# A graph layer and routed experts on one core: the first sixteen gathers read raw rows and are normalised where they land

## The chip, the cores and the metric

One core of a Trainium2 chip runs the kernel. The metric is device time in microseconds; the three timed runs of the kernel before give 2444.83, 2448.35 and 2450.25, median 2448.35.

## The reference, cut to what matters

x is 6250 nodes of 256 numbers, padded to 6272 (49 tiles of 128). There are 206,250 edges (src, dst, weight), sorted by dst. What is computed, in f32:

```
v   = layernorm(x)                                  # (x - mean) / sqrt(var + eps), per row
agg = segment_sum(v[src] * edge_weight, dst)        # the gather and the scatter-add
h   = agg + epsilon * v
h   = relu(layernorm(h @ w1.T + b1) * g1 + beta1)   # 256 -> 512
h   = relu(layernorm(h @ w2.T + b2) * g2 + beta2)   # 512 -> 256
x   = x + h
x   = x + moe(layernorm(x))    # 8 experts, the best two of each row, 256 -> 1024 -> 256, gelu
```

## The kernel before, in words

**The edge stream.** Edges are cut into 1612 steps of 128. A step gathers 128 rows of normalised nodes out of HBM by an indirect DMA that POOL issues (line 563, one row of 1 KB for each partition, into a ring of 16 buffers called `gathered`). DVE builds a 128x128 selection matrix out of the destinations and weights (line 875), and PE multiplies it into a window sum in PSUM (line 632). Sixteen steps make a window; then DVE adds the sum to the two node tiles that the window can touch (line 908, the ring `agg` of 8 tiles). Window i may touch only nodes from `low[i]` to `high[i]`, and 128 nodes from its first destination on.

**What is woven into it.** The order of each engine's program is written out when the kernel is built: `weave` takes the step function of an engine and inserts the work of node pairs (two dense layers and the routing, 25 pairs) and of expert tiles (103 of them) at step numbers that `Plan` sets. PE, DVE, ACT, POOL and SP each have their own such order, tied only by semaphores. The first pair stands at step 51, the first expert tile after step 130. POOL's order in the stream is the gathers plus one indirect DMA with add for each expert tile (line 588). Before gather n, when n is 16 or more and a multiple of 4, POOL waits for the products up to n - 12 (`s_partial`, line 562).

**The beginning.** SP loads, in this order: seven groups of seven node tiles of raw x (896 KB each, into `xn`), with the destinations and the next edge's destinations (806 KB each) and the constants (475.5 KB) behind group 0, and the sources and the weights (806 KB each) behind group 1. Then it stores each group, once it is normalised, into the scratch `normed_nodes`, and loads the parameters (lines 296 to 320). DVE takes each group's moments (`norm_group`, lines 790 and 793), ACT takes the square root (line 440), DVE makes the reciprocal and the shift (`scale_and_shift`, lines 799 and 800), and ACT rewrites the group in place (line 444); the last four tiles of the last group are DVE's (line 844). Between groups 2 and 3 DVE checks the order of the edges: a count of falls between neighbouring destinations (lines 807 and 808) and the bounds of each window's first destination (lines 816 to 825), with two small products on PE (lines 612 and 614) to spread and to sum over partitions. The result is a flag, `s_order`. If it were set, all engines would go through a slow path for unsorted edges; for these inputs it is not. Behind it DVE makes the per-window tables (lines 826 to 837).

**The gates ahead of the stream.** POOL waits for all seven stores of `normed_nodes`, for sources and weights, and for `s_order` (lines 545 to 548), and then begins with gather 0. DVE turns the destinations into the columns of the selection (lines 867 to 869), builds seven selections, and waits for every parameter (line 1123) before it goes on. ACT waits for every parameter too (line 446), and then multiplies the normalised nodes by epsilon (line 450, seven instructions); SP stores these as `own_terms` and, when they have landed, loads the experts' second weights, 8 MB, into the same SBUF (lines 324 to 332).

Of the kernel before, what the change touches and what calls it, by code (L numbers as in the profile page):

```python
# [6 lines left out]
P = 128  # L7
# [12 lines left out]
SHARED = 4  # L20
# [105 lines left out]
def gnn_moe(nc, x, src_cols, dst_cols, next_dst_cols, weight_cols, epsilon,  # L126
# [19 lines left out]
    with ExitStack() as ctx:  # L146
        def sb(name, shape, dt=F32):
            return ctx.enter_context(nc.sbuf_tensor(name, shape, dt))

        def sem(name):  # L150
            return ctx.enter_context(nc.semaphore(name))
# [6 lines left out]
        dst_sb, next_dst = flat[:, 0:ET].bitcast(I32), flat[:, ET:2 * ET].bitcast(I32)  # L158
        falls = flat[:, 2 * ET:3 * ET]
        assert 3 * ET <= W_RING * DC * FF  # L160
# [34 lines left out]
        for width in (GROUP * 6, GROUP * 2, NT, NT, W, W, 3 * W, W, W):  # L195
            views.append(early[:, at:at + width])
            at += width
        stats, moments, rstd, shift, first_f, at_f, ok, first_i, at_i = views
        first_i, at_i = first_i.bitcast(I32), at_i.bitcast(I32)
        fall_count, flag = sb("fall_count", [P, 1]), sb("flag", [P, 1])  # L200
# [45 lines left out]
        s_dst, s_const, s_edges, s_param, s_w2 = (sem(n) for n in (  # L246
            "destinations_loaded", "const_loaded", "edges_loaded", "parameters_loaded", "down_weights_loaded"))
        s_sqrt_in, s_sqrt, s_scaling, s_xn = (sem(n) for n in ("variance_ready", "deviation_ready", "scale_and_shift_ready", "normed_ready"))
        s_xn_stored = [sem(f"normed_stored{g}") for g in range(NG)]
        s_own, s_base_done, s_base_stored = sem("own_terms_scaled"), sem("own_terms_final"), sem("own_terms_stored")  # L250
        s_dstf, s_first, s_falls, s_fall_count, s_order, s_tables = (sem(n) for n in (
            "first_dst_float", "first_dst_spread", "falls_counted", "fall_count_ready", "order_known", "edge_tables_ready"))
# [42 lines left out]
        def _(sp):  # L295
# [3 lines left out]
            load_x(0)  # L299
            sp.dma_start(dst_sb, dst_cols).then_inc(s_dst, 16)  # L300
            sp.dma_start(next_dst, next_dst_cols).then_inc(s_dst, 16)
            sp.dma_start(const[:, :], consts).then_inc(s_const, 16)
            load_x(1)
            sp.dma_start(src_sb[:, :], src_cols).then_inc(s_edges, 16)
            sp.dma_start(wgt_sb[:, :], weight_cols).then_inc(s_edges, 16)
            for g in range(2, NG):
                load_x(g)
            sp.dma_start(eps_col, epsilon.to_broadcast([P, 1])).then_inc(s_param, 16)
# [9 lines left out]
            assert len(params) == PARAMS - 1  # L318
# [116 lines left out]
        def _(act):  # L435
            act.wait_ge(s_const, 16)
            for g in range(NG):
                of_group = slice(g * GROUP, (g + 1) * GROUP)
                act.wait_ge(s_sqrt_in, g + 1)
                nc.scalar.activation(rstd[:, of_group], moments[:, 1::2], ACT.Sqrt, bias=ln_eps).then_inc(s_sqrt, 1)  # L440
                act.wait_ge(s_scaling, g + 1)
                for t in range(g * GROUP, (g + 1) * GROUP - (SHARED if g == NG - 1 else 0)):
# [3 lines left out]
            act.wait_ge(s_param, 16 * PARAMS)  # L446
            for g in range(NG):
                act.wait_ge(s_xn_stored[g], 16)
                view = xn[:, g * GROUP * D:(g + 1) * GROUP * D]
                nc.scalar.activation(view, view, ACT.Copy, scale=eps_col).then_inc(s_own, 1)  # L450

# [88 lines left out]
        def _(pool):  # L540
# [66 lines left out]
        def _(pe):  # L607
# [5 lines left out]
            pe.wait_ge(s_falls, 1)  # L613
            nc.tensor.matmul(node[1][:, 0:1], ones, fall_count[:, :], start=True, stop=True).then_inc(s_fall_count, 1)
# [11 lines left out]
            def step(n):  # L626
                i = n // WINDOW
                if n % WINDOW == 0 and i >= 2:
                    pe.wait_ge(s_window, i - 1)
                pe.wait_ge(s_select, n + 1)  # L630
                pe.wait_ge(s_gather[n % RING], 16 * (n // RING + 1))
                nc.tensor.matmul(window[i % 2][:, 0:D], select[:, n % SELS, :], gathered[:, n % RING, :],  # L632
                                 start=(n % WINDOW == 0), stop=(n + 1 == edge_steps(i))).then_inc(s_partial, 1)
# [147 lines left out]
        def _(dve):  # L781
# [4 lines left out]
            def norm_group(g):  # L786
                dve.wait_ge(s_x[g], 16)
                for k in range(GROUP):
                    t = g * GROUP + k
                    ins = dve.bn_stats(stats[:, k * 6:k * 6 + 6], xn[:, t * D:(t + 1) * D])  # L790
                chain(ins)
                for k in range(GROUP):
                    ins = dve.bn_aggr(moments[:, 2 * k:2 * k + 2], stats[:, k * 6:k * 6 + 6])
                ins.then_inc(s_sqrt_in, 1)

            def scale_and_shift(g):
                of_group = slice(g * GROUP, (g + 1) * GROUP)
                dve.wait_ge(s_sqrt, g + 1)
                chain(dve.reciprocal(rstd[:, of_group], rstd[:, of_group]))
                dve.scalar_tensor_tensor(out=shift[:, of_group], in0=moments[:, 0::2], scalar=-1.0, in1=rstd[:, of_group],  # L800
                                         op0=ALU.mult, op1=ALU.mult).then_inc(s_scaling, 1)

            norm_group(0)
# [3 lines left out]
            chain(dve.tensor_tensor(falls, dst_sb, next_dst, ALU.is_gt))  # L807
            dve.tensor_reduce(fall_count[:, :], falls, AX_X, ALU.add).then_inc(s_falls, 1)
            scale_and_shift(0)
            norm_group(1)  # L810
            scale_and_shift(1)
            norm_group(2)
            scale_and_shift(2)
            dve.wait_ge(s_first, 1)
            dve.wait_ge(s_falls, 1)
# [3 lines left out]
            dve.scalar_tensor_tensor(out=ok[:, 2 * W:3 * W - 1], in0=first_f[:, 0:W - 1], scalar=float(P - 1), in1=first_f[:, 1:W], op0=ALU.add, op1=ALU.is_ge)  # L819
            chain(dve.memset(ok[:, 3 * W - 1:3 * W], 1.0))  # L820
            chain(dve.tensor_reduce(flag[:, :], ok[:, :], AX_X, ALU.add))
            dve.wait_ge(s_fall_count, 1)
            chain(dve.tensor_tensor(flag[:, :], flag[:, :], node[1][:, 0:1], ALU.subtract))
            chain(dve.tensor_scalar(flag[:, :], flag[:, :], 3.0 * W - 0.5, None, ALU.is_gt))
# [13 lines left out]
            for g in range(3, NG):  # L838
                norm_group(g)
                scale_and_shift(g)  # L840
            dve.wait_ge(s_scaling, NG)
            for t in range(NT - SHARED, NT):
                view = xn[:, t * D:(t + 1) * D]
                ins = dve.tensor_scalar(view, view, rstd[:, t:t + 1], shift[:, t:t + 1], ALU.mult, ALU.add)
            ins.then_inc(s_xn, 1)
            dve.wait_ge(s_edges, 32)
# [40 lines left out]
            def first_terms():  # L887
                yield 4
                dve.wait_ge(s_own, 2)
                dve.wait_ge(s_zero, 1)  # L890
                dve.tensor_copy(pad[:, D:D + 1], token_no[:, NT:NT + 1])
                dve.tensor_copy(agg[:, D:AGG * D], xn[:, 0:(AGG - 1) * D])
                chain(dve.tensor_copy(agg[:, 0:D], xn[:, (AGG - 1) * D:AGG * D]))
                dve.sem_inc(s_ring, 1)
# [228 lines left out]
            dve.wait_ge(s_param, 16 * PARAMS)  # L1123
# [9 lines left out]
PARAMS = 12  # L1133
# [60 lines left out]
```

## Time and profile before

| what | value |
|---|---|
| median of three runs | 2448.35 us |
| the profiled execution, its own time | 2442.78 us |
| its span, first to last instruction | 2441.0 us |
| mean granted TensorE clock | 0.916 of full speed |
| busy: PE, DVE, ACT, POOL | 83%, 53%, 27%, 70% |
| POOL's gathers: first begins, last begins | 54.5 us, 2240.9 us |
| HBM read and written | 426.62 MB, 95.33 MB |

The profile is one execution, on the same core. Times in it count from the first instruction. The execution took 1.78 us more than its span. A POOL DMA row is the time in which descriptors are made, not the transfer. SPq rows are SP's issues of DMAs.

### The profile page before, as it was taken

The page shows a single profiled execution, that of the slowest core. Times are in us where ns is not written, and L with a number is a line of the kernel's source. Part 1 is how long each engine was busy: PE and PEld are TensorE (multiplying, and loading weights), DVE is VectorE, ACT ScalarE, POOL GpSimd, SP SyncE. Part 2 cuts the span into 40 slices and gives each one's busy share as a digit, 9 for nine tenths or more (in the row PEclk, how much of TensorE's full clock was granted, in tenths as well). Part 3 has the DMA queues.
Part 4 walks back from the last instruction along what each step waited for, and adds up shares of the span by engine and source line. Part 5 has one row for each costly group of instructions (what it writes and reads, how often), then busy time and mean ns, then how long its engine had stood idle before and what let it go on. Part 6 is the DMA issues. An engine that isn't in the chain of part 4 may idle for free. (4 is left out here: it accounts for less than half of the span.)

```text
span 2441.0 us, 40943 instructions
## 1 busy us (share of the span) xinstructions
PE 2030.8 (83%) x9940; PEld 1613.6 (66%) x9940; DVE 1296.8 (53%) x4835; ACT 647.9 (27%) x1576; POOL 1712.6 (70%) x1728
## 2 busy tenths in 40 slices
PE   0777878788888889888889888888888988888897
PEld 0344445477767777676677677777776777776786
DVE  6355454566466456555566556556454566455411
ACT  4101002123223223222123223323323332223442
POOL 0777777777777777777777777777777777776122
PEclk9687777889999989999989989999899999989999
DMA  9954545556766766766666766776766666766473
GB/s 313 306 168 132 156 141 173 172 172 204 219 191 191 210 201 193 218 190 201 180 180 202 215 200 192 230 204 193 227 182 205 202 204 187 212 196 205 134 217 95
DMA packets 225483, 476.87 MB, mean 195 GB/s; under 512 B 42336, under 2 KB 140256, under 8 KB 219488
## 3 DMA queue, kind: packets, MB, share of 16 engines
q0 software_dynamic: 92592, 225.96, 34.8%
q1 hardware_dynamic: 132656, 248.23, 31.0%
q8 instruction: 92, 1.51, 0.3%
q14 instruction: 143, 1.17, 0.2%
HBM read 426.62 MB, written 95.33 MB: 214 GB/s over the span
## 5 line engine op out<-in xcount | busy, mean ns | idle before, releaser
L563 POOL DMA_INDIRECT gathered<-normed_nodes,src_sb x1612 | 1539.6, 955 | 544.2 <-issue 503.7
L632 PE MATMUL window<-gathered,select 128*128 128x256 f32 x3224 | 999.3, 428 | 275.7 <-DMA gathered<-normed_nodes,src_sb 246.8
L875 DVE TENSOR_SCALAR select<-const,rel_sb,wgt_sb 128x128 f32<-128x128 f32 x1612 | 546.2, 364 | 867.1 <-PE window L632 824.4
L632 PEld LDWEIGHTS window<-gathered,select 128*128 128x128 f32 x3224 | 611.5, 209 | 526.3 <-issue 296.8
L728 PEld LDWEIGHTS up<-xt,w_now 128*128 128x128 f32 x3296 | 414.8, 201 | 54.2 <-ACT xt L504 45.1
L728 PE MATMUL up<-xt,w_now 128*128 128x128 f32 x3296 | 426.7, 287 | 24.0 <-ACT xt L504 23.7
L739 PE MATMUL down_bank<-w_all,hid_t 128*128 x1648 | 401.3, 388 | 11.2 <-ACT hid_t L515 6.3
L739 PEld LDWEIGHTS down_bank<-w_all,hid_t 128*128 128x128 f32 x1648 | 314.4, 195 | 69.2 <-issue 29.1
L515 ACT ACTIVATE hid_t<-up,small 128x128 f32<-128x128 f32 x824 | 234.1, 369 | 303.5 <-PE up L728 286.5
L588 POOL DMA_INDIRECT out<-y_sb,goes_to x103 | 164.7, 1599 | 156.5 <-DVE y_sb L1117 128.1
L504 ACT ACTIVATE xt<-xt_bank,small 128x128 f32<-128x128 f32 x206 | 83.2, 454 | 426.7 <-issue 253.7
L454 ACT ACTIVATE n_rstd<-n_moments,const 128x2 f32<-128x2 f32 (+1 forms) x100 | 29.5, 295 | 396.5 <-DVE n_moments L928 364.1
L656 PE MATMUL node<-w_sb,h0t 128*128 128x512 f32 x196 | 104.4, 618 | 1.9 <-ACT h0t L460 1.9
L674 PE MATMUL node<-w_sb,act1t 128*128 128x256 f32 x392 | 102.3, 386 | 0.0
L1115 DVE TENSOR_TENSOR y_sb<-down_bank,bias 128x256 f32<-128x256 f32 x103 | 43.7, 424 | 106.6 <-PE down_bank L739 103.4
L515 ACT ACT_TABLE_LOAD x48 | 61.6, 1283 | 101.3 <-PE up L728 97.8
L674 PEld LDWEIGHTS node<-w_sb,act1t 128*128 128x128 f32 x392 | 76.6, 195 | 11.3 <-ACT act1t L468 0.3
L494 ACT COPY rows<-node 128x260 f32<-128x260 f32 x90 | 29.4, 379 | 183.4 <-PE node L708 183.0
L460 ACT COPY h0t<-node 128x512 f32<-128x512 f32 (+1 forms) x25 | 14.4, 577 | 235.3 <-PE node L649 235.3
L682 PE MATMUL node<-const,normed 128*128 128x128 f32 x98 | 22.9, 376 | 50.2 <-DVE normed L935 50.2
L468 ACT ACTIVATE act1t<-node,small 128x256 f32<-128x256 f32 (+1 forms) x100 | 50.2, 567 | 45.9 <-PE node L666 45.6
L454 ACT ACT_TABLE_LOAD x46 | 59.0, 1283 | 0.8
(164 smaller groups left out, 1352.9 us busy)
## 6 DMA issues: line engine op xcount, KB each, us to landing
w_now<-expert_w SPq DMA_DIRECT2D x103, 1024.0 KB, 6.7
expert_queues<-sorted_rows SPq DMA_DIRECT2D x360, 130.0 KB
gathered<-normed_nodes,src_sb POOLq DMA_INDIRECT x1612
x_in<-expert_queues SPq DMA_DIRECT2D x103, 130.0 KB, 4.8
bias<-expert_b SPq DMA_DIRECT2D x103, 128.0 KB, 5.2
sorted_rows<-rows SPq DMA_DIRECT2D x45, 260.0 KB
w_all<-expert_w SPq DMA_DIRECT2D x8, 1024.0 KB, 17.5
w_all<-x SPq DMA_DIRECT2D x7, 896.0 KB, 11.8
```

Source lines behind the costliest of these rows:

```text
L454: nc.scalar.activation(n_rstd[:, 0:m], n_moments[:, 1:2 * m:2], ACT.Sqrt, bias=ln_eps).then_inc(s_dev, 1)
L468: ins = nc.scalar.activation(act1t[:, c * m * P:(c + 1) * m * P], node[half][:, k * m * P:(k + 1) * m * P], ACT.Relu, bias=beta1_col[:, c: ...
L504: ins = nc.scalar.activation(xt[:, j % 2, c * P:(c + 1) * P], xt_bank[:, c * P:(c + 1) * P], ACT.Identity, bias=ln_b_col[:, col], scale=ln ...
L515: ins = nc.scalar.activation(hid_t[:, j % 2, at * P:(at + 1) * P], up_bank[half][:, n * P:(n + 1) * P], ACT.Gelu, bias=up_bias_col[:, bass ...
L563: pool.indirect_dma_start(gathered[:, n % RING, :], None, x_scratch, bass.IndirectOffsetOnAxis(ap=src_sb[:, n:n + 1], axis=0)).then_inc(s_ ...
L588: pool.indirect_dma_start(out, bass.IndirectOffsetOnAxis(ap=goes_to[:, j % X_RING:j % X_RING + 1], axis=0), y_sb[:, j % 2, :], None, compu ...
L632: nc.tensor.matmul(window[i % 2][:, 0:D], select[:, n % SELS, :], gathered[:, n % RING, :], start=(n % WINDOW == 0), stop=(n + 1 == edge_s ...
L656: ins = nc.tensor.matmul(node[1 - i][:, 0:HID], h0t[:, (i * DC + c) * P:(i * DC + c + 1) * P], w1_sb[:, c * HID:(c + 1) * HID], start=(c = ...
L674: ins = nc.tensor.matmul(node[0][:, i * D:(i + 1) * D], act1t[:, (c * m + i) * P:(c * m + i + 1) * P], w2_sb[:, c * D:(c + 1) * D], start= ...
L728: ins = nc.tensor.matmul(up_bank[half][:, n * P:(n + 1) * P], w1_now[:, of:of + P], xt[:, j % 2, c * P:(c + 1) * P], start=(c == 0), stop= ...
L739: ins = nc.tensor.matmul(down_bank[:, 0:D], hid_t[:, j % 2, c * P:(c + 1) * P], w, start=(c == 0), stop=(c == FC - 1))
L875: dve.tensor_scalar(select[:, n % SELS, :], iota, rel_sb[:, n:n + 1], wgt_sb[:, n:n + 1], ALU.is_equal, ALU.mult).then_inc(s_select, 1)
```

## The change

It does these things:

1. **Sixteen gathers out of raw x.** After the sources have landed (`s_src`), POOL issues gathers 0 to 15 out of `x` itself, ahead of its waits for the stores and for the order. In the stream `step(n)` does nothing for n below 16.
2. **They are normalised in their buffers.** DVE takes the moments of the 16 gathered tiles after the last group, ACT the root, DVE the reciprocal and shift, ACT rewrites the 16 tiles one by one; PE's first 16 steps wait for these (`s_raw`) in place of the gathers' own semaphores.
3. **The order check.** The falls and the second copy of the destinations are gone. In their place DVE reduces the destinations to each window's least and greatest for each partition (four reductions over 128x1612 in all, two of them over the last 12 columns), and compares these with the window's first destination. PE's sum comes behind the comparisons. The check and the tables stand behind all groups.
4. **The groups.** `norm_group(g)` now stands ahead of `scale_and_shift(g - 1)`, with two sets of statistics, and DVE normalises one tile of each group and three of the last.
5. **The loads.** Constants and sources come behind group 0, destinations behind group 6; the weights are loaded only ahead of the store of group 5.
6. **The gates.** DVE's wait for the parameters moves from before the stream to step 20 of it, ACT's to behind the epsilon products, which wait for epsilon alone. The first own terms are copied at step 10, not 4.

```
-            sp.dma_start(next_dst, next_dst_cols).then_inc(s_dst, 16)
...
+            sp.dma_start(src_sb[:, :], src_cols).then_inc(s_src, 16)
+            for g in range(1, NG):
+                load_x(g)
             sp.dma_start(dst_sb, dst_cols).then_inc(s_dst, 16)
...
             for g in range(NG):
-                sp.wait_ge(s_xn, g + 1 if g < NG - 1 else NG + 1)
+                if g == NG - 2:
+                    sp.dma_start(wgt_sb[:, :], weight_cols).then_inc(s_weights, 16)
+                sp.wait_ge(s_xn, g + 1)
+                sp.wait_ge(s_xn_too, g + 1)
...
# ScalarE
+            act.wait_ge(s_raw_var, 1)
+            nc.scalar.activation(raw_rstd[:, :], raw_moments[:, 1::2], ACT.Sqrt, bias=ln_eps).then_inc(s_raw_dev, 1)
+            act.wait_ge(s_raw_shift, 1)
+            for n in range(RAW):
+                nc.scalar.activation(gathered[:, n, :], gathered[:, n, :], ACT.Identity, bias=raw_shift[:, n:n + 1], scale=raw_rstd[:, n:n + 1]).then_inc(s_raw, 1)
+            act.wait_ge(s_eps, 16)
...
# GpSimd
+            pool.wait_ge(s_src, 16)
+            for n in range(RAW):
+                pool.indirect_dma_start(gathered[:, n, :], None, x,
+                                        bass.IndirectOffsetOnAxis(ap=src_sb[:, n:n + 1], axis=0)).then_inc(s_gather[n], 16)
             for g in range(NG):
                 pool.wait_ge(s_xn_stored[g], 16)
-            pool.wait_ge(s_edges, 32)
             pool.wait_ge(s_order, 1)
...
             def step(n):
+                if n < RAW:
+                    return
...
# VectorE
             norm_group(0)
+            for g in range(1, NG):
+                norm_group(g)
+                scale_and_shift(g - 1)
             dve.wait_ge(s_const, 16)
-            dve.wait_ge(s_dst, 32)
+            dve.wait_ge(s_dst, 16)
             dve.tensor_copy(first_f[0:1, :], dst_sb[0:1, 0::WINDOW]).then_inc(s_dstf, 1)
...
+            scale_and_shift(NG - 1)
+            for n in range(RAW):
+                dve.wait_ge(s_gather[n], 16)
+                ins = dve.bn_stats(raw_stats[:, n * 6:n * 6 + 6], gathered[:, n, :])
+            chain(ins)
+            for n in range(RAW):
+                ins = dve.bn_aggr(raw_moments[:, 2 * n:2 * n + 2], raw_stats[:, n * 6:n * 6 + 6])
+            ins.then_inc(s_raw_var, 1)
+            whole = (W - 1) * WINDOW
+            for k, op in enumerate((ALU.min, ALU.max)):
+                part = extremes[:, k * W:(k + 1) * W]
+                dve.tensor_reduce(part[:, 0:W - 1], dst_sb[:, 0:whole].rearrange("p (w n) -> p w n", n=WINDOW), AX_X, op)
+                ins = dve.tensor_reduce(part[:, W - 1:W], dst_sb[:, whole:ET], AX_X, op)
+            chain(ins)
+            dve.wait_ge(s_raw_dev, 1)
+            chain(dve.reciprocal(raw_rstd[:, :], raw_rstd[:, :]))
...
+            dve.tensor_tensor(ok[:, 2 * W:3 * W], extremes[:, 0:W], first_f[:, :], ALU.is_ge)
+            chain(dve.scalar_tensor_tensor(out=ok[:, 3 * W:4 * W], in0=extremes[:, W:2 * W], scalar=-float(P - 1), in1=first_f[:, :], op0=ALU.add, op1=ALU.is_le))
+            chain(dve.tensor_reduce(misfits[:, :], ok[:, :], AX_X, ALU.add))
+            dve.tensor_scalar(misfits[:, :], misfits[:, :], -1.0, 4.0 * W, ALU.mult, ALU.add).then_inc(s_misfits, 1)
+            dve.wait_ge(s_all_misfits, 1)
+            chain(dve.tensor_scalar(flag[:, :], node[1][:, 0:1], 0.5, None, ALU.is_lt))
```

## Rows read from the trace of the kernel before

**Rows 1.** The page: PE's busy time, then the costliest groups of the stream
```profile
PE 2030.8 (83%) x9940; PEld 1613.6 (66%) x9940; DVE 1296.8 (53%) x4835; ACT 647.9 (27%) x1576; POOL 1712.6 (70%) x1728
...
L563 POOL DMA_INDIRECT gathered<-normed_nodes,src_sb x1612 | 1539.6, 955 | 544.2 <-issue 503.7
L632 PE MATMUL window<-gathered,select 128*128 128x256 f32 x3224 | 999.3, 428 | 275.7 <-DMA gathered<-normed_nodes,src_sb 246.8
...
L588 POOL DMA_INDIRECT out<-y_sb,goes_to x103 | 164.7, 1599 | 156.5 <-DVE y_sb L1117 128.1
```

**Rows 2.** Waits of POOL: us in total, times, the longest
```profile
POOL gathered L563 <- issue: 503.7, 1479, 53.4
...
POOL gathered L563 <- PE window L632: 39.6, 130, 0.3
```

**Rows 3.** Line 563 alone: ns least, median, most; first and last start
```profile
L563 POOL DMA_INDIRECT gathered<-normed_nodes,src_sb x1612: 942/946/1482, 54.5 to 2240.9; - x180
```

**Rows 4.** Timeline, POOL and PE around step 16: start, length, us
```profile
71.54 0.95 POOL L563 DMA_INDIRECT gathered<-normed_nodes,src_sb  x1 [0.30 <-issue]
...
75.29 0.95 POOL L563 DMA_INDIRECT gathered<-normed_nodes,src_sb  x1 [0.30 <-PE window L632]
...
78.99 1.19 PE L632 MATMUL window<-gathered,select 128*128 128x256 f32 x2 [3.75 <-DMA gathered<-normed_nodes,src_sb]
```

**Rows 5.** Timeline of the beginning, all engines: start, length, us
```profile
13.49 1.83 DVE L808 TENSOR_REDUCE fall_count<-w_now 128x1 f32<-128x1612 f32 x1
...
15.38 0.59 PE L614 MATMUL node<-fall_count,const 128*128 128x1 f32 x2 [2.80 <-DVE fall_count L808]
...
20.66 2.39 DVE L790 BATCH_NORM_STATS2 hid_t<-w_all 128x6 f32<-128x256 f32 x7 [0.82 <-DMA w_all<-x]
...
24.34 0.26 DVE L816 COPY hid_t<-node 128x101 f32<-128x101 f32 x1
...
26.25 0.25 DVE L826 TENSOR_TENSOR hid_t<-hid_t,const 128x101 f32<-128x101 f32 x1
...
28.88 2.38 DVE L790 BATCH_NORM_STATS2 hid_t<-w_all 128x6 f32<-128x256 f32 x7
31.29 0.58 DVE L793 BATCH_NORM_AGGREGATE hid_t<-hid_t 128x2 f32<-128x6 f32 x7
...
32.23 0.20 DVE L799 RECIPROCAL hid_t<-hid_t 128x7 f32<-128x7 f32 x1 [0.37 <-ACT hid_t L440]
...
32.55 2.38 DVE L790 BATCH_NORM_STATS2 hid_t<-w_all 128x6 f32<-128x256 f32 x7
32.67 3.55 ACT L444 ACTIVATE w_all<-w_all,hid_t 128x256 f32<-128x256 f32 x7 [0.47 <-DVE hid_t L800]
...
45.30 1.38 DVE L844 TENSOR_SCALAR w_all<-w_all,hid_t 128x256 f32<-128x256 f32 x4
47.20 1.00 DVE L867 TENSOR_SCALAR w_now<-w_now 128x1612 int32<-128x1612 int32 x1 [0.52 <-issue]
...
50.57 1.89 DVE L875 TENSOR_SCALAR select<-const,rel_sb,wgt_sb 128x128 f32<-128x128 f32 x7
...
54.52 1.14 POOL L563 DMA_INDIRECT gathered<-normed_nodes,src_sb  x1 [53.45 <-issue]
...
58.95 11.87 ACT L450 ACTIVATE w_all<-w_all,small 128x1792 f32<-128x1792 f32 x7 [12.06 <-DMA token_no<-token_cols]
...
59.48 5.24 PE L632 MATMUL window<-gathered,select 128*128 128x256 f32 x12 [43.51 <-DMA gathered<-normed_nodes,src_sb]
...
63.27 0.35 DVE L875 TENSOR_SCALAR select<-const,rel_sb,wgt_sb 128x128 f32<-128x128 f32 x1 [0.51 <-PE window L632]
```

**Rows 6.** Stretches: length, busy by engine, PE clock, DMA share, GB/s
```profile
22.00:32.00 10.00, 0.00 (x0) 0.00 (x0) 8.97 (x48) 5.38 (x12) 0.00 (x0) 1.00 1.10 352
80.00:100.00 20.00, 14.49 (x37) 7.46 (x36) 7.40 (x21) 0.00 (x0) 15.11 (x16) 0.80 1.00 354
```

**Rows 7.** The page: POOL's DMA queue: packets, MB, share of 16 engines
```profile
q0 software_dynamic: 92592, 225.96, 34.8%
```

More of the change, by code:

```diff
@@ L19 @@
 GROUP = 7
-SHARED = 4
+SHARED = (1, 1, 1, 1, 1, 1, 3)
+RAW = 16
 ROUTED = 2
@@ L123, in __init__, with gnn_moe @@
                     after += TAIL_EVERY
-def gnn_moe(nc, x, src_cols, dst_cols, next_dst_cols, weight_cols, epsilon,
+def gnn_moe(nc, x, src_cols, dst_cols, weight_cols, epsilon,
             w1t, w2t, gnn_rows, g1t, beta1t, wr, br, ln_gt, ln_bt, expert_w1, expert_w2,
@@ L157, in gnn_moe @@
         flat = w1_now[:, :]
[L158 to L160 removed]
+        dst_sb = flat[:, 0:ET].bitcast(I32)
         src_sb, rel_sb, wgt_sb = sb("src_sb", [P, ET], I32), sb("rel_sb", [P, ET]), sb("wgt_sb", [P, ET])
@@ L194, in gnn_moe @@
         views = []
-        for width in (GROUP * 6, GROUP * 2, NT, NT, W, W, 3 * W, W, W):
+        for width in (2 * GROUP * 6, 2 * GROUP * 2, NT, NT, W, W, 4 * W, W, W, 2 * W, RAW * 6, RAW * 2, RAW, RAW):
             views.append(early[:, at:at + width])
             at += width
-        stats, moments, rstd, shift, first_f, at_f, ok, first_i, at_i = views
+        stats, moments, rstd, shift, first_f, at_f, ok, first_i, at_i, extremes, raw_stats, raw_moments, raw_rstd, raw_shift = views
+        assert at <= 2 * FF
         first_i, at_i = first_i.bitcast(I32), at_i.bitcast(I32)
-        fall_count, flag = sb("fall_count", [P, 1]), sb("flag", [P, 1])
+        misfits, flag = sb("misfits", [P, 1]), sb("flag", [P, 1])
         unordered = sb("unordered", [P, 1], I32)
@@ L299, in _ @@
             load_x(0)
+            sp.dma_start(const[:, :], consts).then_inc(s_const, 16)
+            sp.dma_start(src_sb[:, :], src_cols).then_inc(s_src, 16)
+            for g in range(1, NG):
+                load_x(g)
             sp.dma_start(dst_sb, dst_cols).then_inc(s_dst, 16)
-            sp.dma_start(next_dst, next_dst_cols).then_inc(s_dst, 16)
[L302 to L308, printed above, removed]
+            sp.dma_start(eps_col, epsilon.to_broadcast([P, 1])).then_inc(s_eps, 16)
             for g in range(NG):
-                sp.wait_ge(s_xn, g + 1 if g < NG - 1 else NG + 1)
+                if g == NG - 2:
+                    sp.dma_start(wgt_sb[:, :], weight_cols).then_inc(s_weights, 16)
+                sp.wait_ge(s_xn, g + 1)
+                sp.wait_ge(s_xn_too, g + 1)
                 sp.dma_start(tile_rows(x_scratch, g * GROUP, GROUP), group_view(g)).then_inc(s_xn_stored[g], 16)
@@ L437, in _ @@
             for g in range(NG):
-                of_group = slice(g * GROUP, (g + 1) * GROUP)
+                of_group, m = slice(g * GROUP, (g + 1) * GROUP), (g % 2) * 2 * GROUP
                 act.wait_ge(s_sqrt_in, g + 1)
-                nc.scalar.activation(rstd[:, of_group], moments[:, 1::2], ACT.Sqrt, bias=ln_eps).then_inc(s_sqrt, 1)
+                nc.scalar.activation(rstd[:, of_group], moments[:, m + 1:m + 2 * GROUP:2], ACT.Sqrt, bias=ln_eps).then_inc(s_sqrt, 1)
                 act.wait_ge(s_scaling, g + 1)
-                for t in range(g * GROUP, (g + 1) * GROUP - (SHARED if g == NG - 1 else 0)):
+                for t in range(g * GROUP, (g + 1) * GROUP - SHARED[g]):
                     view = xn[:, t * D:(t + 1) * D]
@@ L612, in _ @@
             nc.tensor.matmul(node[0][:, 0:W], ones[0:1, :], first_f[0:1, 0:W], start=True, stop=True).then_inc(s_first, 1)
-            pe.wait_ge(s_falls, 1)
-            nc.tensor.matmul(node[1][:, 0:1], ones, fall_count[:, :], start=True, stop=True).then_inc(s_fall_count, 1)
+            pe.wait_ge(s_misfits, 1)
+            nc.tensor.matmul(node[1][:, 0:1], ones, misfits[:, :], start=True, stop=True).then_inc(s_all_misfits, 1)
             pe.wait_ge(s_order, 1)
@@ L794, in norm_group @@
                 ins.then_inc(s_sqrt_in, 1)
             def scale_and_shift(g):
-                of_group = slice(g * GROUP, (g + 1) * GROUP)
+                of_group, m = slice(g * GROUP, (g + 1) * GROUP), (g % 2) * 2 * GROUP
                 dve.wait_ge(s_sqrt, g + 1)
                 chain(dve.reciprocal(rstd[:, of_group], rstd[:, of_group]))
-                dve.scalar_tensor_tensor(out=shift[:, of_group], in0=moments[:, 0::2], scalar=-1.0, in1=rstd[:, of_group],
+                dve.scalar_tensor_tensor(out=shift[:, of_group], in0=moments[:, m:m + 2 * GROUP:2], scalar=-1.0, in1=rstd[:, of_group],
@@ L801, in scale_and_shift @@
                                          op0=ALU.mult, op1=ALU.mult).then_inc(s_scaling, 1)
+                dve.wait_ge(s_scaling, g + 1)
+                for t in range((g + 1) * GROUP - SHARED[g], (g + 1) * GROUP):
+                    view = xn[:, t * D:(t + 1) * D]
+                    ins = dve.tensor_scalar(view, view, rstd[:, t:t + 1], shift[:, t:t + 1], ALU.mult, ALU.add)
+                ins.then_inc(s_xn_too, 1)
             norm_group(0)
+            for g in range(1, NG):
+                norm_group(g)
+                scale_and_shift(g - 1)
@@ L837, in _ @@
             dve.tensor_scalar(cols[:, W:2 * W], first_i[:, :], AGG - 1, 8, ALU.bitwise_and, ALU.logical_shift_left)
[L838 to L846, printed above, removed]
+            dve.wait_ge(s_weights, 16)
             dve.wait_ge(s_order, 1)
@@ L1130, in _ @@
                 dve.wait_ge(s_list, NQ)
-PARAMS = 12
+PARAMS = 11
 def kernel(**inputs):
```

53 lines of the change are left out of this document (24 added, 29 removed).

## The prediction

> **What bounds the kernel now.** I read the page first. It shows PE busy for 83% of the span, and yet PE waited 246.8 us at line 632 for gathers [rows 1]: the products of the stream wait for something slower. The reader should then look at POOL, which makes the gathers, with its view of waits. Its 544 us of idle time at line 563 are one wait of 53.4 us at the start and some 0.3 us ahead of each gather; the 130 gathers put down to PE (where the ring's wait stands) also never waited longer than 0.3 us [rows 2]. So between its first gather at 54.5 us and its last at 2240.9 us POOL was never held up by anybody [rows 3]. One gather takes 0.946 us and 0.30 us between, a pitch of 1.25 us. From gather 16 at 75.29 us [rows 4] the remaining 1595 pitches make 1994 of the 2166 us that passed until 2240.9. The 172 us left are the output DMAs in the stream: at 1.6 + 0.3 us [rows 1] they would be 90 of the 103, as many as stand ahead of the tail by the plan, within a few. The stream is POOL's own pace. The 200 us behind it (the last pairs and expert tiles) begin when the stream ends, whenever that is. The timeline of the beginning tells the rest: what must be over before gather 0 may start.
>
> So the question is one number: **when can POOL issue gather 16?** Before it is 75.29 us. Each microsecond that it comes earlier is one off the end, if nothing new holds POOL.
>
> **The new chain to gather 16.** It may not start before PE has done four steps; these need selections, and those are at the end of DVE's work. I follow DVE.
>
> 1. *The loads.* Before, group 2 of x was the eighth transfer, 6.54 MB with all ahead of it, and DVE got it at 20.66 us [rows 5]: 350 MB per ms from 2 us on. At 22 to 32 us the rate is 352 GB/s with the DMA engines full [rows 6]. I take 355. Sources (2.23 MB in the new order) land at 8.3 us by that sum, 10 with what is in flight beside them, so POOL issues the raw gathers from about 10 to 30 us. They are 2.1 MB, and POOL's queue moved 226 MB in 34.8% of 2441 us [rows 7], so 266 MB per ms of a full machine: 7.9 us of all DMA engines, taken from the loads and stores. Group 6 (7.74 MB) lands at 2 + 21.8 + 7.2 = 31.0 us, destinations at 34.1.
> 2. *The groups.* One group costs DVE 2.99 us for moments (28.88 to 31.87), 0.32 for reciprocal and shift (32.23 to 32.55), and a tile 0.345 (1.38 for four) [rows 5]. Together 3.7 us, with no wait for ACT any more, so that seven groups keep up with the loads. Moments of group 6 end at 34.0, scale of group 5 and its tile at 34.7, the first destinations 0.2 later, scale of group 6 and three tiles at 36.3.
> 3. *Moments of the gathered tiles.* 16 x 0.34 + 16 x 0.083 = 6.8 us [rows 5]: 43.1. Gather 15 is issued by 30 us. Under heavy stores a gather took up to 7.45 us from its start to its use (71.54 to 78.99) [rows 4], so it has landed by about 38; DVE reads it at 41.
> 4. *Extremes.* Two reductions of 1600 columns at the 1.83 us of line 808 [rows 5] and two small ones at 0.15: 3.9 us, 47.0. With reciprocal and shift 0.4: 47.4. ACT's root lies beside. ACT then rewrites 16 tiles at 3.55 / 7 = 0.51 us, done at 55.6, ahead of PE.
> 5. *The check.* Before, 1.91 us from line 816 to line 826 (24.34 to 26.25) [rows 5], with PE's sum already done. Now one comparison more, a longer reduction, and PE's sum in the chain: 0.75 us from the end of line 808 (15.32) through line 614 (15.97) to DVE. I take 3.0 us: order known at 50.4. The tables take 2.63 us (26.25 to 28.88): 53.0.
> 6. *Columns and selections.* 0.52 us for the branch and 3.37 from line 867 to the first selection [rows 5]: 56.9. A selection takes 0.35 us, and I add 0.12 for the semaphore: PE's first step at 57.4 (before: 59.48), since the wait for the parameters is gone. Four steps took 3.79 us (59.48 to 63.27) [rows 5], when PE came from idleness as it does now. Gather 16 starts at **61.2 us**.
>
> **The other gates must be over by then.** All stores: 8.6 MB of loads, 0.8 of weights and 6.4 of stores at 355, plus the 7.9 us of the raw gathers, give 2 + 44.5 + 7.9 = 54.4 us, 7 us ahead. The weights, before the last two stores, about 49 against 53.5 needed; if that cover of some 4 us is gone they delay DVE one for one. ACT's epsilon products (11.87 us) start at 55.6 in place of 58.95, so own terms and expert weights start some 3 us earlier; DVE's own-terms copies at step 10 wait for two of them, done at 59.0, step 10 comes at 66. Parameters on SP come after the last store, land near 60, are wanted at step 20. The falls (3.65 us of DVE) and one load of 0.8 MB go; both are in the sums above. The rest of POOL's issues is unchanged: gathers 0 to 15 cost the same 20 us, but earlier, while POOL stood idle.
>
> **Does POOL then run free?** A step of PE takes 5.24 / 6 = 0.87 us [rows 5]. Gather 20 needs product 8: 57.4 + 8 x 0.87 = 64.4, and POOL is there at 66.2. Gather 24 needs product 12: 67.9 plus the copies, against 71.2. From there PE gains 0.38 us each step on POOL. During the own-terms and weight traffic (80 to 100 us: DMA share 1.00 [rows 6]) POOL did not wait before; PE is now nearer the ring's limit, but at 76 us it is 7 steps behind and the ring allows 12.
>
> **Sum.** 75.29 - 61.2 = 14.1 us. The profiled execution took 2442.78 us, so 2428.7; it stood 5.6 us below the median of 2448.35, to which I apply the same gain: **2434.2 us**. Bounds of the unseen parts: 16-wide segments in the reductions have no row; the add at 1.83 us is nearest, 1.0 (line 867's form) and twice 1.83 are the ends, -1.7 to +3.7 us. Loads beside raw gathers have no row either: without any slowing DVE ends 1.5 us earlier; at half rate for all the 20 us, 3 us later. A gather reading x and not the scratch is the same 1 KB rows, taken at equal cost; a gather that lands at 44 rather than 41 costs 3 more. With both gains the likeliest case gives 17 to 18 us; the three losses don't add up in full, since they share DVE's idle time, and I set its lower end at a gain of 8.
>
> No row of before has gathers beside SP's loads of x; the nearest are gathers beside SP's stores, which still landed [rows 4]. The Trainium skill (DMA: Bandwidth & Descriptors, Queues, rings and completion order) says that each DMA engine takes turns between the queues that have work, packet by packet. By that rule the raw gathers cannot be starved by the loads but cost them up to half their rate while gathers are outstanding, which speaks against the change at the loads and for it at gather 15; by the rule alone (an estimate of mine from it) group 6 would come 3 us later than my 31.0 and the gain would be 11 us. That gathers land at all beside full stores [rows 4, 6] agrees with it.
>
> **Rivals.**
>
> *A. The stores bind.* With 17.9 MB through full engines, the scratch may not be stored by 61.2 us. For it: the DMA share is at 1.10 already at 22 to 32 us [rows 6]. Against: before, 16.4 MB were through by 54.5 us though SP stood waiting for the last group at 47. If everything went at the gathers' 266, the last store would land at 2 + 67 = 69 us; gather 16 then, gain 6 us: 2442. Chance 0.12.
>
> *B. PE, not POOL, sets the pace in the middle.* PE is 83% busy. Then only PE's earlier start counts, 59.48 - 57.4 = 2 us: 2446. Against: POOL's waits of 0.3 us at most. Chance 0.06.
>
> *C. Slower: the raw gathers land late.* POOL's queue gets its turn only when SP's has drained. The last gather must then wait for loads, stores and parameters, 59 us, and the rest of the chain behind it (last moments 1.7, extremes 3.9, the rest up to gather 16 about 14) takes it to 79 us, 4 us behind now, plus 1 to 2 us as own terms and weights slip too: 2453.5. It decides against the change once gather 15 lands after about 55 us. Against: between 60 and 100 us gathers landed beside full store traffic within 7.45 us [rows 4, 6]. Chance 0.05.
>
> *D. It doesn't do what it says:* the new check takes these edges for unsorted, and the slow path runs for milliseconds. The last window was not held to 128 nodes before; its padding points at node 6271, its first destination is near 6204, within 127. Chance under 0.01, outside the range.
>
> **Chances.** The forecast 0.77, A 0.12, B 0.06, C 0.05. A measurement of this kernel can tell about 0.2%, 4.9 us, from no change. Faster by more than that takes the forecast and most of A: 0.87. Within it B, a part of A and half of C: 0.09. Slower 0.04. The range takes the forecast's 8 to 18 us with 2 us of scatter below, and A: 2428 to 2442.
>
> **What would show it.** First raw gather at 9 to 12 us; DVE's last moments of gathered tiles near 43, `unordered` written near 50, first selection near 57, PE's first product near 57.4, gather 16 near 61 with PE's product as the last thing it waited for; all later POOL gathers without a wait above 0.3 us; last gather near 2227. Wrong, if gather 16 waits for a store (A), if POOL's gathers show long waits for PE after gather 20 (B), or if a moment of a gathered tile waits for its DMA beyond 44 us (C).

## The result, and the profile after

The changed kernel took a median of 2439.11 us over eight runs (2430.40 to 2442.55) beside 2447.92 for eight of the kernel before: a ratio of 0.9960, with a 95% interval from 0.9948 to 0.9972, so a gain of 8.8 us where 14.1 was forecast. Twice more, unaltered, it gave 0.9951 (0.9935 to 0.9968) on chip 2 and 0.9955 (0.9941 to 0.9968) on chip 14. The profiled execution took 2430.40 us, 12.4 less than that of before, and is among the shortest of its kernel.

The page, which answers to [rows 1], and the groups of the stream:

```profile
PE 2028.8 (84%) x9940; PEld 1613.9 (66%) x9940; DVE 1308.6 (54%) x4876; ACT 654.3 (27%) x1588; POOL 1712.5 (71%) x1728
...
L577 POOL DMA_INDIRECT gathered<-normed_nodes,src_sb x1596 | 1524.0, 955 | 520.9 <-issue 446.1
L649 PE MATMUL window<-gathered,select 128*128 128x256 f32 x3224 | 999.7, 427 | 240.7 <-DMA gathered<-normed_nodes,src_sb 206.3
```

Nothing seems to have happened here: the same work at the same mean durations. What moved is where it stands. The view of the tile `gathered` on POOL (least, median, most in ns; first and last start), and POOL's waits (total, times, longest), beside [rows 2, 3]:

```profile
L577 POOL DMA_INDIRECT gathered<-normed_nodes,src_sb x1596: 940/946/1677, 64.5 to 2230.7; - x200
L556 POOL DMA_INDIRECT gathered<-x,src_sb x16: 942/946/1144, 9.7 to 28.7; - x16
```
```profile
POOL gathered L577 <- issue: 446.1, 1464, 0.3
...
POOL gathered L577 <- PE window L649: 74.2, 130, 34.9
```

The 16 raw gathers run from 9.7 to 29.6 us. Then POOL waits 34.9 us, for PE, and issues gather 16 at 64.5 us (75.29 before). Of the 74.2 us put down to PE the rest is 129 times 0.3. Gather 16 came 10.8 us earlier and the last gather 10.2. The timeline from the last groups to gather 16 (start, length, us), which answers to [rows 5]:

```profile
30.78 2.38 DVE L808 BATCH_NORM_STATS2 hid_t<-w_all 128x6 f32<-128x256 f32 x7
33.19 0.58 DVE L811 BATCH_NORM_AGGREGATE hid_t<-hid_t 128x2 f32<-128x6 f32 x7
...
34.17 3.05 ACT L447 ACTIVATE w_all<-w_all,hid_t 128x256 f32<-128x256 f32 x6 [0.47 <-DVE hid_t L818]
...
37.13 0.29 ACT L443 ACTIVATE hid_t<-hid_t,const 128x7 f32<-128x7 f32 x1
37.45 0.20 DVE L817 RECIPROCAL hid_t<-hid_t 128x7 f32<-128x7 f32 x1 [2.73 <-ACT hid_t L443]
...
38.87 5.32 DVE L836 BATCH_NORM_STATS2 hid_t<-gathered 128x6 f32<-128x256 f32 x16
...
44.22 1.17 DVE L839 BATCH_NORM_AGGREGATE hid_t<-hid_t 128x2 f32<-128x6 f32 x16
45.30 1.78 DVE L844 TENSOR_REDUCE hid_t<-w_now 128x100 f32<-128x1600 int32 x1
...
49.37 0.26 DVE L852 COPY hid_t<-node 128x101 f32<-128x101 f32 x1
49.49 7.97 ACT L453 ACTIVATE gathered<-gathered,hid_t 128x256 f32<-128x256 f32 x16 [3.76 <-DVE hid_t L849]
...
52.11 0.15 DVE L861 TENSOR_SCALAR unordered<-flag 128x1 int32<-128x1 f32 x1
...
56.20 1.00 DVE L895 TENSOR_SCALAR w_now<-w_now 128x1612 int32<-128x1612 int32 x1 [1.31 <-issue]
...
59.56 2.88 DVE L903 TENSOR_SCALAR select<-const,rel_sb,wgt_sb 128x128 f32<-128x128 f32 x10
...
60.01 11.28 PE L649 MATMUL window<-gathered,select 128*128 128x256 f32 x38 [8.13 <-DVE select L903]
...
63.80 0.35 DVE L903 TENSOR_SCALAR select<-const,rel_sb,wgt_sb 128x128 f32<-128x128 f32 x1 [0.51 <-PE window L649]
64.53 0.94 POOL L577 DMA_INDIRECT gathered<-normed_nodes,src_sb  x1 [34.91 <-PE window L649]
```

The reader should look at the bracket behind 37.45. DVE has the last group's moments at 33.77 us, but ACT takes the root only at 37.13: its program has the six tiles of group 5 first (34.17 to 37.22). DVE stands 2.73 us for a 0.29 us instruction. Everything behind it is late by that.

**Where executions differ.** An execution is three pieces: up to gather 16; from there to the last gather; the tail, which is everything behind the last gather. The middle column below is the second piece. Of the thirteen profiles of this study, with the granted clock in the first 60 us of the tail (for the runs with 28 raw gathers, gather 28 less 15 us stands for gather 16):

| run | gather 16 | to the last gather | tail | clock |
|---|---|---|---|---|
| before | 75.3 | 2165.6 | 200.1 | 0.97 |
| changed | 64.5 | 2166.2 | 197.9 | 1.00 |
| e1 | 64.6 | 2169.2 | 200.6 | 0.94 |
| e11 | 64.2 | 2167.3 | 201.6 | 0.97 |
| e10 | 64.5 | 2167.0 | 207.1 | 0.86 |
| e2 | 70.4 | 2166.5 | 204.3 | 0.94 |
| e3 | 64.0 | 2170.9 | 198.3 | 1.00 |
| e4 | 61.7 | 2167.7 | 204.8 | 0.94 |
| e5 | 68.6 | 2165.1 | 203.1 | 0.94 |
| e6 | 55.7 | 2173.1 | 203.8 | 0.94 |
| e7 | 55.6 | 2169.7 | 202.9 | 0.94 |
| e8 | 42.5 | 2180.9 | 200.8 | 0.94 |
| e9 | 42.5 | 2171.0 | 197.3 | 0.97 |

Three stretches behind the last gather, each 60 us (length, busy and count by engine, granted clock, DMA share, GB/s), of the changed kernel, of e1 and of e10:

```profile
2230.70:2290.70 60.00, 50.69 (x286) 40.59 (x286) 33.43 (x156) 24.86 (x61) 13.51 (x12) 1.00 0.40 122
```
```profile
2233.80:2293.80 60.00, 52.01 (x279) 41.33 (x278) 31.74 (x147) 23.93 (x56) 13.54 (x12) 0.94 0.37 117
```
```profile
2231.50:2291.50 60.00, 51.81 (x241) 40.30 (x242) 27.19 (x127) 22.15 (x50) 9.70 (x9) 0.86 0.29 91
```

At 0.86 only 241 products are done in the 60 us, at 1.00 it is 286. The tail scatters by some 9 us, with no edit to it; its three shortest stand at 0.97 and 1.00, its longest at 0.86. The timed difference of two kernels must be read through this; gather 16 is read to 0.4 us.

### The profile page after: what moved, and what is told of

Same layout as the page of the kernel before. It is cut to its first block and busy times, and to the rows that moved or that the text cites. A ratio compares the mean times of both kernels' runs of the same rounds, so it can differ in the third digit from the quotient of the medians.

```text
span 2428.6 us, 41004 instructions
## 1 busy us (share of the span) xinstructions
PE 2028.8 (84%) x9940; PEld 1613.9 (66%) x9940; DVE 1308.6 (54%) x4876; ACT 654.3 (27%) x1588; POOL 1712.5 (71%) x1728
## 5 line engine op out<-in xcount | busy, mean ns | idle before, releaser
L577 POOL DMA_INDIRECT gathered<-normed_nodes,src_sb x1596 | 1524.0, 955 | 520.9 <-issue 446.1
```

## The experiments

**e1, e11. The changed kernel, unaltered.**

> The changed kernel, unaltered, for a second profile. Its eight times lay at 2430.4 and 2430.7 and, six of them, at 2438 to 2443, while its first profile was one of the short ones, with gather 16 at 64.53 us and the last gather at 2230.7. If the beginning makes the difference between short and long executions, gather 16 stands some 8 us later in a long one; if it is the middle, gather 16 is at 64.5 again and the distance from gather 16 to the last gather, 2166.2 us, is 8 us longer with long waits of POOL in it; if it is the tail, both stay and the tail of 198 us grows to 206.

Ratio 0.9951; the profiled execution took 2436.22 us against 2430.40 of the first. Gather 16 at 64.57, last gather 3.1 us later, tail 2.7 longer: half middle, half tail, nothing at the beginning. The middle has no waits of POOL; its gathers were busy 1527.0 us in all against 1524.0.

> The changed kernel unaltered once more, on the chip of the other two, to have its time beside theirs. Gather 16 at 64.5 +- 0.2; from there to the last gather 2165 to 2171 us; the tail 198 to 205 us, the short ones where the granted clock of the tail's first 60 us is 1.00, the long ones where it is 0.94.

Ratio 0.9955. Gather 16 at 64.21, 0.1 us outside what was expected; 2167.3 and 201.6 are inside.

**e2. Only the raw gathers undone.**

```
-                if n < RAW:
-                    return
...
-                if n < RAW:
-                    pe.wait_ge(s_raw, n + 1)
-                else:
-                    pe.wait_ge(s_gather[n % RING], 16 * (n // RING + 1))
+                pe.wait_ge(s_gather[n % RING], 16 * (n // RING + 1))
...
-            for n in range(RAW):
-                dve.wait_ge(s_gather[n], 16)
-                ins = dve.bn_stats(raw_stats[:, n * 6:n * 6 + 6], gathered[:, n, :])
...
```

> Only the raw gathers are undone: gathers 0 to 15 read the scratch behind the stores and nothing is normalised in the buffers; load order, groups, check and gates stay as changed. Theory (POOL's stream is the pace, gather 16 the mark): DVE has 7 us less to do, so the order is known at about 45 and the first selection at 53; the stores, with 2.1 MB less in the queues, land near 47 to 50; gather 0 then, gather 16 at 20.8 us behind it, 68 to 71, so 4 to 7 us earlier than before the change and 4 to 6 later than with it: 2441 to 2444 beside 2439 for the changed kernel. Rival (the raw gathers bring nothing, the rest does it): the time of the changed kernel or less.

Ratio 0.9979 (0.9970 to 0.9989), median 2441.88. The order was known at 45.4 us and gather 0 came at 48.62:

```profile
48.62 1.48 POOL L567 DMA_INDIRECT gathered<-normed_nodes,src_sb  x1 [47.55 <-issue]
```

Gather 16 stood at 70.4. So loads, groups, check and gates by themselves bring it 4.9 us forward (75.3 before).

**e3. Only the raw gathers, on the kernel before**, with its loads, falls, groups and gates; the moments of the gathered tiles stand behind line 845.

```
+            pool.wait_ge(s_src, 16)
+            for n in range(RAW):
+                pool.indirect_dma_start(gathered[:, n, :], None, x,
+                                        bass.IndirectOffsetOnAxis(ap=src_sb[:, n:n + 1], axis=0)).then_inc(s_gather[n], 16)
...
             ins.then_inc(s_xn, 1)
+            for n in range(RAW):
+                dve.wait_ge(s_gather[n], 16)
+                ins = dve.bn_stats(raw_stats[:, n * 6:n * 6 + 6], gathered[:, n, :])
...
```

> The kernel before with the raw gathers alone: old load order, old check with its falls, old groups, old gates; the moments of the gathered tiles stand behind the last group. Theory: DVE finishes the last group near 47 to 50 us (the raw gathers take 8 us of the DMA engines from the loads), 7 us for the gathered tiles, 4 for columns, PE's first product near 58 to 61, gather 16 near 63 to 66: as early as with the whole change, so 2436 to 2441. Rival (the new check, order of loads and groups are needed to make room on DVE): gather 16 at 70 or later, 2443 or more.

Ratio 0.9969 (0.9958 to 0.9981), median 2438.67, gather 16 at 64.0:

```profile
L577 POOL DMA_INDIRECT gathered<-normed_nodes,src_sb x1596: 942/946/1638, 64.0 to 2234.9; - x200
```

By that mark the raw gathers alone do all that the whole change does. The times of the two overlap in their intervals, so whether the rest is worth anything on top of them isn't settled by them; the trace shows no part of it ahead of gather 16. So the two parts of the change don't add: alone they give 11.3 (here) and 4.9 us (e2), together 10.8. The trace of e3 shows where the rest goes:

```profile
45.55 1.38 DVE L861 TENSOR_SCALAR w_all<-w_all,hid_t 128x256 f32<-128x256 f32 x4
...
59.08 2.88 DVE L903 TENSOR_SCALAR select<-const,rel_sb,wgt_sb 128x128 f32<-128x128 f32 x10
```

Here DVE is done with the groups at 46.9 us, 8.0 later than in the changed kernel (38.95), and yet it begins the selections 0.5 earlier (59.08 against 59.56). What the new order of loads and groups frees on DVE, the check and the tables take, which the change puts behind the gathered tiles (45.3 to 54.9 us in the changed kernel).

**e4. The root of group g+1 ahead of ACT's rewriting of group g.**

```
                 act.wait_ge(s_scaling, g + 1)
+                if g + 1 < NG:
+                    root(g + 1)
```

> The changed kernel with one order turned: ACT takes the root of group g+1 ahead of rewriting group g, so DVE's wait of 2.73 us before the last reciprocal should vanish (under 0.5 left). Theory: everything behind it on DVE and gather 16 come 2 to 2.7 us earlier, 62.0 to 62.5, and so does the last gather; the time 2436 to 2438 beside 2439. Rival (something else, a DMA, stands just behind that wait): gather 16 moves by less than 0.5.

DVE's wait is gone, and gather 16 came 2.8 us earlier:

```profile
34.93 0.18 DVE L824 RECIPROCAL hid_t<-hid_t 128x7 f32<-128x7 f32 x1
...
57.46 5.02 PE L656 MATMUL window<-gathered,select 128*128 128x256 f32 x15 [8.13 <-DVE select L910]
...
61.74 0.95 POOL L584 DMA_INDIRECT gathered<-normed_nodes,src_sb  x1 [31.75 <-PE window L656]
```

The last gather came at 2229.4 us, 1.3 to 4.4 earlier than in the three unaltered profiles. Ratio 0.9952 (0.9934 to 0.9970), e1 on the same chip 0.9951: in the time nothing is to be seen of it. Its profiled tail was 204.8 us at a clock of 0.94.

**e5. Gather 16 held until 14 products are done.**

```
+                if n == RAW:
+                    pool.wait_ge(s_partial, 14)
+                elif n >= RING and n % FREED == 0:
```

> The changed kernel, but POOL holds gather 16 until 14 products are done in place of 4. From the changed kernel's trace product 4 is at 63.8 us and product 14 near 70 to 72, so gather 16 comes at 71 to 73, some 7 to 8 us later. Theory (POOL's stream is the pace, one for one): last gather at gather 16 plus 2166 to 2171, so 2238 to 2243, and the time 7 to 8 above the changed kernel, near 2445. Rival (PE sets the pace in the middle and takes the delay up): last gather within 3 us of the changed kernel's.

A miss in size: gather 16 came at 68.62, only 4.1 us later. PE's 16 first steps took 8.6 us here, 0.53 each on the mean, and not the 0.86 that I had carried on from the first four. From gather 16 to the last one it was 2165.1 us, the theory's piece at its short end; so the last gather, 2233.7, is 1.7 us behind the mean of the three unaltered profiles, inside their scatter. The time, 0.9982 (0.9972 to 0.9992), is longer than the changed kernel's in its three comparisons, by 5 to 8 us, though e5 was not run beside it. By the trace alone this run doesn't tell the theories apart. e9 below does, with 22 us at the mark and 17 to 20 at the last gather.

**e6. The 16 raw tiles in SBUF of their own**, a free part of the buffers of the expert weights, so that gather 16 finds its ring buffer empty.

```
+        side = flat[:, 2048:2048 + RAW * D].rearrange("p (n d) -> p n d", d=D)
...
-                if n >= RING and n % FREED == 0:
+                if n >= RAW + RING and n % FREED == 0:
                     pool.wait_ge(s_partial, n - RING + FREED)
...
+                    sp.wait_ge(s_partial, RAW)      # ahead of the first expert weights
```

> The changed kernel with the 16 raw tiles in buffers of their own (the free part of the expert weights' ring) so that gather 16 finds its ring buffer empty and doesn't wait for PE. Theory: the next gate is the last store of the scratch or the order, both near 52 to 54 us; gather 16 at 53 to 55 with POOL's wait ended by something else than PE, last gather near 2221 to 2225, the time 8 to 11 us under the changed kernel, 2427 to 2431. Rival (PE, which still starts at 60.0, becomes the pace): POOL waits for PE by several us at gathers 32 and later, and the last gather moves by under 5.

Ratio 0.9927 (0.9910 to 0.9943), median 2432.25. Gather 16 at 55.65, while PE still began at 59.96:

```profile
55.65 1.62 POOL L580 DMA_INDIRECT gathered<-normed_nodes,src_sb  x1 [26.07 <-issue]
56.15 1.00 DVE L899 TENSOR_SCALAR w_now<-w_now 128x1612 int32<-128x1612 int32 x1 [1.31 <-issue]
57.19 1.00 DVE L900 CAST rel_sb<-w_now 128x1612 f32<-128x1612 int32 x1
...
57.58 1.70 POOL L580 DMA_INDIRECT gathered<-normed_nodes,src_sb  x1 [0.30 <-issue]
58.10 1.05 DVE L901 TENSOR_SCALAR wgt_sb<-wgt_sb,flag 128x1612 f32<-128x1612 f32 x1
```

Of the 8.9 us at the mark only 1.9 to 5.0 reached the last gather, 2228.8 (2230.7 to 2233.8 in the three unaltered profiles); the rival's "under 5" came true, though not by its waits. From gather 16 to gather 32 it took 22.4 us, 1.6 more than in the changed kernel: the first two gathers stand beside DVE's wide instructions. The rest of the stretch had no wait of POOL above 0.3 us; its gathers were busy 1530.1 us in all, 6 more than in the first profile of the changed kernel. My theory of one for one held for the place of the gate and not for the stream behind it, which fell short of it by 4 to 7 us. The rival's long waits for PE were not there; where the rest of the 8.9 us went stays open. In e7, with the same mark, the last gather came at 2225.3.

**e7. e6 and e4 together.**

> Buffers of their own and the root first. Theory: if the order is the gate of gather 16, it comes 2.5 us earlier than with the buffers alone, 50.5 to 52; if the last store is, it does not move (stores were issued at 41 to 44 us and took some 10 us), and only PE starts earlier, which buys nothing. I hold the stores for likelier: gather 16 within 1.5 us of the run with the buffers alone.

Gather 16 at 55.60, though the order was known 2.6 us earlier (49.6):

```profile
49.48 0.15 DVE L872 TENSOR_SCALAR unordered<-flag 128x1 int32<-128x1 f32 x1
...
55.52 1.10 DVE L908 TENSOR_SCALAR wgt_sb<-wgt_sb,flag 128x1612 f32<-128x1612 f32 x1
55.60 1.15 POOL L587 DMA_INDIRECT gathered<-normed_nodes,src_sb  x1 [25.72 <-issue]
```

What it waited for is shown by the view of the last store of the scratch:

```profile
L316 SPq DMA_DIRECT2D normed_nodes<-w_all x1: 2656/2656/2656, 41.3 to 41.3; - x1
...
  POOL gathered L587: 25.7, 1
...
DMA to landing us min/median/max: 12.5/12.5/12.5
```

The store was issued at 41.3 us and landed 12.5 later, at 53.8; POOL's wait of 25.7 us is put down to it, and the gather starts 1.8 us behind. So behind PE stands the last store of the scratch. Ratio 0.9930 (0.9913 to 0.9947).

**e8. 28 raw gathers**, 16 where e6 has them and 12 in the part of the second weights' buffer that nodes don't fill; the check ahead of their moments.

```
-RAW = 16
+RAW = 28
+SIDE = 16
...
+        past = w2_all[:, NT * D:NT * D + (RAW - SIDE) * D].rearrange("p (n d) -> p n d", d=D)
```

> 28 raw gathers in place of 16, all in side buffers (16 as in the run before, 12 in the part of the second weights that nodes don't use), the check ahead of their moments, the root first. Theory: POOL issues them from 10 to 45 us; the stores land 4 to 6 us later (1.6 MB more), near 57 to 59, and gather 28 starts then; DVE's first selection near 62, so PE is 12 to 20 steps behind at first and POOL waits for it once or twice near gather 44 to 60 before PE catches up. Against the 16 in side buffers 12 gathers of 1.25 us are saved, minus the later stores: 8 to 10 us, last gather near 2212 to 2216, time 2417 to 2423. Rival (PE does not catch up beside own terms and expert weights traffic): last gather no earlier than with 16 side buffers, and long waits for PE in POOL's view.

Ratio 0.9901 (0.9885 to 0.9918), median 2426.44. Gather 28 at 57.5 as expected, but the last at 2223.4, not 2212 to 2216. A new wait had come:

```profile
130.09 4.27 SPq L353 DMA_DIRECT2D x_tile<-x  x1
...
143.50 0.42 DVE L1014 SCALAR_TENSOR_TENSOR x_tile<-second,x_tile 128x256 f32<-128x256 f32 x1 [19.94 <-DMA x_tile<-x]
...
148.33 0.94 POOL L594 DMA_INDIRECT gathered<-normed_nodes,src_sb  x1 [7.42 <-PE window L667]
```

The stream was now so early that the first pair was ready before SP, busy with the 8 MB of expert weights, had issued its load. DVE stood 19.9 us, built no selections, PE ran dry and POOL's ring was full.

**e9. e8 with that load ahead of the weights.**

```
             sp.wait_ge(s_ring, 1)
+            sp.dma_start(x_tile[:, 0:1, :], tile_rows(x, 0, 1)).then_inc(s_xg, 16)
             for e in range(E):
```

> The kernel with 28 raw gathers, with one issue moved: SP loads the first pair's tile of x ahead of the eight loads of expert weights, not behind them. In the 28-raw run DVE stood 19.9 us at the first pair for this tile (issued at 130 us, since SP was held by the weights' loads), and POOL waited once 7.4 us for PE at 140 us. Theory: both waits vanish, the last gather comes 7 to 9 us earlier than in that run (2223.4), at 2214 to 2217, and the time falls to 2417 to 2421. Rival (POOL's wait at 140 us came from PE itself, which began late and works at a low clock): DVE's wait goes, POOL still waits 5 us or more for PE between 80 and 150 us, and the last gather moves by less than 3.

DVE's wait for the tile is gone, and so is POOL's of 7.4 us; the 1.8 that are left stand at 81 us, where e8 has them too, the wait that was expected behind the late start of PE:

```profile
POOL gathered L596 <- issue: 453.1, 1446, 12.8
...
POOL gathered L596 <- PE window L669: 43.2, 137, 1.8
```

The last gather came at 2213.5, 9.9 us before e8's. Median 2415.15, ratio 0.9875 (0.9857 to 0.9893): some 32 us under the kernel before and 20 under the changed one, e11, by the medians on the same chip.

**e10. DVE's wait for all parameters put back ahead of the stream.**

> The changed kernel with DVE's wait for all parameters put back ahead of the stream (ahead of the eighth selection). The parameters landed near 60 to 62 us, when DVE has built seven selections from 59.6 to 61.5. Theory: a wait of under 1 us, no step of PE is late, gather 16 at 64.5 as before, and no difference in time: this part of the change is worth nothing by itself. Rival: the parameters land behind the stores late enough (65 or more) to hold the eighth selection; product 4 needs only four, so even then gather 16 stays and only gather 20 may wait 1 to 3 us.

Gather 16 at 64.54, and DVE went from the seventh selection to the next with no gap. Ratio 0.9957 (0.9944 to 0.9970) beside 0.9955 for e11. This part of the change is worth nothing that can be measured.

## Why the prediction was right, and where it was wrong

**What bounds the kernel: held.** POOL never waits more than 0.3 us between gather 16 and the last in any profile but e8 and e9, and that piece takes 2165 to 2173 us wherever it starts (e8 apart, where it was stopped). The three that start earliest, e6, e7 and e9, lie in the longer half, at 2170 to 2173: not quite one for one, and why is open.

**The loads (step 1): landed as forecast, but they did not set the pace.** The raw gathers ran from 9.7 us. Group 6 was issued at 14.0 us and landed 16.1 later, at 30.1 (31.0 forecast); without the raw gathers, in e2, 11.5 later, at 25.5. But DVE waited for a load only at groups 0 and 1, in both, and began group 6 at 30.78 and at 30.69. That is its own pace, and that it agrees with 31.0 is luck; the 1.5 us that DVE would gain without any slowing of the loads were not there. What 16 raw gathers cost the stores can be read between e2 and e6, both held by the last store at the end: it landed at 46.6 and at 53.9, and the first gather out of the scratch stood at 48.62 and 55.65, so 7.0 us, against 7.9. I had made an estimate from the Trainium skill (DMA: Bandwidth & Descriptors, Queues, rings and completion order): half of the engines for the gathers, and group 6 some 3 us later, at 34. The trace shows 30.1. A likely reason, argued and not tested: POOL makes a gather of 131 KB only every 1.25 us, 105 GB/s, where the engines moved 351 at 10 to 20 us, so its queue may often have nothing for its turn. DVE found gather 15 landed.

**The groups (step 2): the step that failed.** I wrote "with no wait for ACT any more". That counted ACT's work and not its order, in which the wait lay: the root of the last group stood behind six tiles of group 5. DVE ended at 38.95, not 36.3. e4 moves the root, and 2.8 us come back at gather 16.

**Moments, extremes, check:** 6.5, 3.65 and 2.8 us against 6.8, 3.9 and 3.0. The segments of 16 columns cost nothing over one long row (1.78 us for 1600, against 1.83 for 1612). The order was known at 52.3, of which 2.65 is step 2.

**Columns and selections (step 6): two terms too small.** The gap at the branch took 1.31 us and not 0.52. And I let gather 16 start with the fourth product; from DVE's use of that product (63.80) to POOL's start (64.53) it was 0.73 us. Before, POOL had no long wait there, so no row showed what it takes to start behind one. With 2.65 from step 2, 0.8 and 0.7 less 0.8 of the shorter terms, that is the 3.3 us between 61.2 and 64.5. I had also given PE's earlier start to the removed wait for parameters; e10 shows that the wait held nothing, as seven selections are built ahead.

**Other gates: held, closely.** The last store was forecast at 54.4. It landed at 53.6 in the changed kernel and at 53.9 and 53.8 in e6 and e7, where POOL, with nothing else to wait for, started at 55.6.

**The sum.** 10.8 us at gather 16 in place of 14.1. In the main comparison 8.8 were measured, in the two repetitions 11.7 and 12.6 by the medians. These stand on both sides of 10.8, by less than the stream and the tail scatter. Like for like the profiles gave 12.4, of which 2.2 is a tail at a clock of 1.00.

**The rivals.** A (stores bind) is wrong for this kernel and right for the next one: when gather 16 no longer waits for PE, at 64.5, the stores hold it until 55.6. (The 16.4 MB that it counts for the kernel before are 16.6.) B (PE sets the pace) and C (raw gathers starved) did not happen, nor did D: POOL ran straight into the stream, with no slow path.

## What to carry to other kernels

Where one engine's issue rate is the pace, find the first instruction of its unbroken run and list every gate ahead of it with its time: each one removed is worth at most the distance to the next (here PE at 64.5, the last store at 55.6; of those 8.9 us 1.9 to 5.0 reached the last gather). Work taken from behind a gate to the front of it gains only as the buffers that it fills don't stand in the way of what follows. When a stream is moved forward, look for what was placed by absolute time and not by step; a load behind 8 MB of others was harmless until the stream was 20 us earlier. And of an in-order engine, read its order and not only its load: 0.29 us of ACT cost 2.73 of DVE.

## What the runs showed of the hardware that I had not expected

**Gathers stretched beside DVE.** In e6 the first two gathers took 1.62 and 1.70 us, not 0.95, beside lines 899 to 901; in the changed kernel one beside the copy of the own terms took 1.68:

```profile
67.02 1.68 POOL L577 DMA_INDIRECT gathered<-normed_nodes,src_sb  x1 [0.30 <-issue]
67.49 1.09 DVE L918 COPY agg<-w_all 128x1792 f32<-128x1792 f32 x1
```

The Trainium skill (SBUF — State Buffer, Who interferes with whom) says that copy, cast and tensor_scalar of DVE can hold an exclusive lock on the port pair that GpSimd needs for its descriptors; the trace agrees, with 0.7 us each. In e7 a gather that began 0.08 us behind line 908, of the same form as 901, was only 0.2 longer, 1.15. In all four the gather ends 0.12 to 0.13 us behind the end of the DVE instruction (67.02 + 1.68 against 67.49 + 1.09), so what it loses depends on where in its time that one ends. That this is what makes whole streams differ by up to 6 us of gather time (1524.0 to 1530.1) is an argument; no run here took the cause away.

**The tail's clock.** The work behind the last gather, the same in all, took 197.9 to 207.1 us in the changed kernel and its repetitions, e10 among them, at granted clocks of 1.00 to 0.86 in the first 60 us. What decides it was not tested.
